# The first layer norm of batches 2 to 7 in an audio encoder layer: statistics and aggregations over three periods in place of two

**Profile.** How to read it: one execution, slowest core, us unless ns; L and a number is a source line. 1 busy time by engine, 2 the same in 40 slices (tenths; PEclk the granted TensorE clock), 3 DMA queues, 4 the chain that set the end, 5 groups by cost and what they waited for, 6 DMA issues and landing times. The chain is left out here.

```text
span 1229.2 us, 35913 instructions
## 1 busy us (share of the span) xinstructions
PE 1143.8 (93%) x13493; PEld 858.8 (70%) x13493; DVE 1130.3 (92%) x1957; ACT 978.4 (80%) x2027; POOL 333.1 (27%) x739
## 2 busy tenths in 40 slices
PE   7898999899999999999999999999999999889897
PEld 4576767677777767776777767776777767666666
DVE  2446999999999999999999999999999999999995
ACT  2354888888888888888888888888888888766775
POOL 2114122511244122521244122521254122311001
PEclk9999999999999999999999999999999999989999
DMA  3001000100001000110011000110011000110000
GB/s 100 29 1 58 17 16 21 59 20 13 21 34 58 18 16 22 60 33 12 21 39 54 18 16 21 60 33 15 19 40 53 18 15 21 59 32 17 17 21 27
DMA packets 36977, 37.61 MB, mean 31 GB/s; under 512 B 5254, under 2 KB 36678, under 8 KB 36806
## 3 DMA queue, kind: packets, MB, share of 16 engines
q1 hardware_dynamic: 36678, 35.21, 8.6%
q10 hardware_dynamic: 128, 0.10, 0.0%
HBM read 22.51 MB, written 12.49 MB: 28 GB/s over the span
## 5 line engine op out<-in xcount | busy, mean ns | idle before, releaser
L738 PE MATMUL pair<-stack 98*128 98x128 bf16 (+1 forms) x3072 | 465.7, 247 | 36.0 <-ACT pen L1285 33.2
L1285 ACT ACTIVATE pen<-pair,top_b 128x746 bf16<-128x746 f32 x384 | 339.3, 884 | 123.5 <-DVE top_b L1480 118.7
L738 PEld LDWEIGHTS pair<-stack 98*128 98x128 bf16 (+1 forms) x3072 | 269.9, 98 | 233.3 <-ACT pen L1285 100.5
L1276 ACT ACTIVATE wT<-pair 128x384 f32<-128x384 f32 x768 | 334.9, 494 | 37.3 <-PE pair L738 36.3
L1480 DVE MAX8 top_b<-rest 128x8 f32<-128x746 f32 x384 | 355.5, 926 | 7.7
L1467 DVE MAX8 top_a<-pair 128x8 f32<-128x746 f32 x384 | 356.3, 928 | 5.3 <-PE pair L738 5.0
L1473 DVE MATCH_REPLACE8 rest<-top_a,pair 128x746 f32<-128x746 f32 x384 | 354.6, 923 | 0.6 <-issue 0.6
L738 PE MATMUL pair<-neg_big,pen 128*128 128x128 bf16 x2304 | 309.7, 220 | 0.0
L738 PEld LDWEIGHTS pair<-neg_big,pen 128*128 128x128 bf16 x2304 | 225.9, 98 | 1.9
L709 POOL CAST shift<-top_a 128x2 bf16<-128x2 f32 x192 | 37.0, 193 | 624.2 <-DVE top_a L1467 495.8
L738 PE MATMUL pair<-W_cols,wo_cols 128*128 128x128 f32 x1084 | 170.5, 288 | 4.8 <-ACT kT L1231 2.7
(11 more groups left out here) (168 smaller groups left out, 1175.5 us busy)
## 6 DMA issues: line engine op xcount, KB each, us to landing
qk_parts<-parts SPq DMA_DIRECT2D x48, 192.0 KB, 2.0
stack<-qk_parts SPq DMA_DIRECT2D x126, 72.0 KB
stack<-qk_parts SPq DMA_DIRECT2D x126, 48.0 KB
stack<-qk_parts SPq DMA_DIRECT2D x126, 24.0 KB
x_sb<-in_x_dram SPq DMA_DIRECT2D x16, 187.5 KB
out_dram<-res SPq DMA_DIRECT2D x7, 320.0 KB
out_dram<-res SPq DMA_DIRECT2D x8, 53.0 KB
W_rows<-in_L_tok_W_dram SPq DMA_DIRECT2D x1, 320.0 KB, 2.9
```

Source lines behind the costliest of these rows:

```text
L738: return nc.tensor.matmul(o, lhsT=l, rhs=r, start=start, stop=stop, skip_group_check=True)
L1276: nc.scalar.activation(wT[:, (i // GROUP) % 2, 3 * f:3 * f + 3, i % GROUP, :], pair[2][:, f, 0:3 * P].rearrange("p (k q) -> p k q", q=P), ...
L1285: nc.scalar.activation(halves(pen[:, s, 0:N]), pair[s][:, :, 0:H2], ACT.Relu, bias=top_b[:, s, 7:8], scale=-1.0).then_inc(s_pen, 1)
```

**Timings so far.**

- median of 3 runs: 1230.06 us (1229.4 to 1231.27)
- the profiled execution: 1230.96 us, span 1229.2 us
- TensorE matmul busy: 1143.8 us (93%)
- VectorE busy: 1130.3 us (92%)
- ScalarE busy: 978.4 us (80%)
- GpSimd busy: 333.1 us (27%)
- `top_a`, L1467, x384: 928 ns each, 5.3 us of idle time before them in all
- `rest`, L1473, x384: 923 ns each, 0.6 us of idle time before them in all
- `top_b`, L1480, x384: 926 ns each, 7.7 us of idle time before them in all

**Reference program.**

```python
h = relu(windows_of_5(x) @ W.T + b)             # x is (8, 750, 128), h is (8, 746, 128)
h = gamma * (h - mean_over_all_tokens) * rsqrt(var + 1e-5) + beta
n = layernorm(h)                                # the first layer norm, per token
h = h + softmax((n @ Wq + bq) * s @ (n @ Wk + bk).T) @ n
y = layernorm(h)                                # the second layer norm
y = y + depthwise_conv3(y) + pos_b
q, k, v = split(y @ qkv_w.T + qkv_b)            # 8 heads of 16
# per head and query: softmax over the 16 largest logits alone, times v
return h + heads @ wo_w.T + wo_b
```

**Patch.** For the fronts of batches 2 to 7 (`fb > 1`) VectorE's twelve small operations of the first layer norm are laid into five slots of the periods at places 2, 4 and 6 (early and late at 2 and 4, early at 6), in place of four slots at places 2 and 4. Its early slot lies between `top_a` and `rest` of the first step, its late slot between `rest` and `top_b` of the second. GpSimd's part for tiles 0 to 2 goes from place 2 to place 4, and that for tiles 3 to 5 from place 4 to place 6. TensorE's jobs keep their places. The front of batch 1 stays as it was. No new function is called.

```diff
--- before.py
+++ after.py
@@ -584,7 +584,8 @@
             pool.wait_ge(s_small, 3)
 
             def front_ops(p, fb):
-                for ln, at, tiles in ((0, STATS1_AT, range(3)), (0, AGGR1_AT, range(3, NT)),
+                for ln, at, tiles in ((0, STATS1_AT if fb == 1 else AGGR1_AT, range(3)),
+                                      (0, AGGR1_AT if fb == 1 else AGGR1_AT + 2, range(3, NT)),
                                       (1, LN2_AT[2], range(3)), (1, LN2_AT[5], range(3, NT))):
                     if p == at:
 
@@ -1421,9 +1422,14 @@
             def early_ops(p, fb):
 
                 if p == STATS1_AT:
-                    statistics(0, range(0, 3), fb)
-                if p == AGGR1_AT:
+                    statistics(0, range(0, 2) if fb > 1 else range(0, 3), fb)
+                if p == AGGR1_AT and fb > 1:
+                    aggregates(0, range(1, 3), fb)
+                    statistics(0, range(3, 5), fb)
+                if p == AGGR1_AT and fb == 1:
                     statistics(0, range(3, NT), fb)
+                if p == AGGR1_AT + 2 and fb > 1:
+                    aggregates(0, range(4, NT), fb)
                 if p in EXP_AT:
 
                     t = EXP_AT.index(p)
@@ -1436,9 +1442,15 @@
 
             def late_ops(p, fb):
 
-                if p == STATS1_AT:
+                if p == STATS1_AT and fb > 1:
+                    statistics(0, range(2, 3), fb)
+                    aggregates(0, range(0, 1), fb)
+                if p == STATS1_AT and fb == 1:
                     aggregates(0, range(0, 3), fb)
-                if p == AGGR1_AT:
+                if p == AGGR1_AT and fb > 1:
+                    statistics(0, range(5, NT), fb)
+                    aggregates(0, range(3, 4), fb)
+                if p == AGGR1_AT and fb == 1:
                     aggregates(0, range(3, NT), fb)
                     if fb == 1:
                         scaled_rows(fb)
```

**Effect.** The edit cost 2.7% of the run time.

The changed kernel takes 1263.97 us (median of 4 runs, 1263.36 to 1264.18), against 1230.23 us before (the median with one more run than in the table above). The ratio is 1.0273, with a 95% interval of 1.026 to 1.0286. That is 33.7 us more, about 5.6 us for each of the six batches whose front was changed. The range of the prediction ended at 1263. The profiled execution took 1263.36 us, with a span of 1261.6 us.

A forecast was written before the change was run, and what follows sets the result against it. VectorE was taken to set the pace: 4.2 us of late scores less 0.1 us gained, about 4.1 us for each of six batches, 25 us in all, made 1255 us, 8 times in 10 between 1248 and 1263.

The forecast's parts named there:

- VectorE's gain is small: In the changed fronts, two of a batch's six aggregations hide between dependent passes, gaining at most 0.1 to 0.2 us.
- GpSimd starts behind `shift` and needs 3.9 us: Tiles 0 to 2: GpSimd ends 3.9 us after place 4's `shift`, transposes 1.6 us late, VectorE waiting 1.0 us.
- The second rows come 4.2 us late in all, and VectorE loses it whole: Tiles 3 to 5: done at 392.0, wanted at 387.78; next period's scores about 4.2 us late, all lost on VectorE.
- The sum: About 4.1 us lost for each of six batches, 25 us in all, giving 1255 us.
- the loss of the granted clock: Slow side: gaps of 3 us in TensorE could cost its granted clock, each batch losing some us more.
- The way to the other side: Waits overlap unseen slack, only hidden aggregations count: 6 times 0.15 us less, 1229.2 us; faster by over 0.2%: 0.03.

**Why the prediction was wrong: the late rows cost what was forecast, the half clock behind them was left out of the sum.**

**The main cause.** The kernel took 1263.97 us in place of 1230.23, 33.7 us more, because GpSimd's two parts of the first layer norm were put one period later, each behind the `shift` that waits for both steps' `top_a`. TensorE then has to wait for the scaled rows `xn` twice in each of six batches, 1.56 and about 3.3 us in batch 3. The scores stand behind that job in TensorE's program, and VectorE, which has no slack, waits for the scores. With GpSimd's parts alone moved and VectorE's order left as it was before, the kernel took 1266.31 us, 36.5 us more than before on the same chip: all of the loss. About 26 us of it are the lateness itself and 7 to 8 us the granted TensorE clock, which falls to half in and behind the waits. With idle matmuls (whose results nobody reads) laid into the waits, which keep the clock at 1.00 in these batches and leave the rows as late as they were, the kernel took 1255.45 us, 26.1 us more than the kernel before on the same chip (1229.33).

**VectorE's gain is small: right.** The prediction allowed 0.1 to 0.2 us a batch for aggregations that hide between two dependent passes. In the front of batch 3 the period at place 2 shrank from 5.95 us (371.81 to 377.76) to 5.82 (376.12 to 381.94 in the changed kernel), the one at place 4 stayed at 5.95, and in the early slot of place 6 two aggregations took no time: from `top_a` to the `rest` that depends on it were 1.09 us (384.80 less 383.71) before and 1.09 (388.98 less 387.89) after. That is 0.13 us a batch, 0.8 us in all.

**GpSimd starts behind `shift` and needs 3.9 us: right.** It was forecast that the first rows would come 1.6 us late and the scores keep VectorE waiting for 1.0 us. TensorE waited 1.56 us and VectorE 0.80. GpSimd's time is mostly the three row scalings, 2.36 us. The Trainium skill, in "GPSIMD Engine Reference", section "Elementwise — side-by-side cycle accounting", gives GpSimd about 2.6 cycles an element where VectorE needs about one, and ties the 2.6 to `tensor_tensor` with its two input tensors. The scaling here reads one tensor: GpSimd took 0.797 us for a tile and VectorE 0.342 us for the same operation in the first batches (66 to 114 us), where it scales the rows itself. GpSimd is the slower one in the trace too, 2.3 times, and the cycles of an element were not measured.

**The second rows come 4.2 us late in all, and VectorE loses it whole: right.** In batch 2, where half clock lengthened neither wait, the waits were 0.83 and 3.45 us, 4.28 together. With the clock held at 1.00 by idle matmuls they were 0.80 and 3.47 in batch 3. With GpSimd's second part alone moved, the first wait was gone, the second was 3.44 us where the clock held, and the kernel took 1259.04 us.

**The sum: wrong, by one term.** The prediction made 25 us of six times 4.1 us, at full clock. It named the loss of the granted clock only as something on the slow side, some us a batch, and priced it at nothing in the likeliest case. The clock fell in or shortly behind the waits of all six batches, twice in two of them, and not only behind gaps of 3 us, as the prediction had it: in batch 2 it fell right behind a wait of 1.59 us. In batch 3 it was 1.00 up to 395 us, then 0.50 until 402, while TensorE had been busy again since 396.3; transposes took 0.87 us in place of 0.52 and scores 0.94 in place of 0.54. VectorE's second wait grew from 3.45 to 4.73 us and a third of 1.22 us came behind it. Over six batches the rows put 8.6 us on it; against the run that keeps the clock up it is 33.7 less 26.1, 7.6 us; with GpSimd's second part alone moved, idle matmuls saved 29.2 less 22.1, 7.1 us. Added to the forecast of 1255, any of these gives 1262 to 1264. The runs give less than the rows at least in part because of one wait outside the six batches: VectorE's wait for scores some 140 us before the end, where the clock falls in every kernel, was 0.17 us in the trace of the changed kernel and 1.90 us in the one with idle matmuls. Over the six batches alone VectorE's waits are 34.3 against 25.9 us, 8.4 apart.

**The way to the other side** was that the rows would be in time and only hidden aggregations count. It needed slack in front of the transposes, and there was none beyond what the sum had taken off.

**What stays open.** The kernel with GpSimd's parts alone moved was 2.3 us slower at the median than the full change, and their runs overlap (1263.62 to 1267.29 and 1263.36 to 1264.18). The spans of their traces differ by 2.8 us (1264.4 and 1261.6). In the six batches VectorE's waits differ by only 0.7 us (35.0 against 34.3), and the regrouping explains 0.8. The largest part lies outside them, in a wait for scores some 140 us before the end:

```profile
1128.01 0.94 DVE L1468 MAX8 top_a<-pair 128x8 f32<-128x746 f32 x1 [2.01 <-PE pair L739]
```

In the trace of the full change this wait is 0.17 us (at 1125.24). The kernel before has it with 2.01 us too (at 1092.87), so it does not come from the change. What decides how much of this fall of the clock reaches VectorE was not tried.

**What to carry to other kernels.**

Before an operation is moved a slot later on a side engine, follow its result to the job that takes it, and look at what stands behind that job in the consumer's program: here a 0.13 us gain on the busiest engine was traded for 4.3 us, since the next scores were queued behind the transposes. Where the sum then opens a wait of some microseconds on TensorE, price half clock behind it as a term of the likeliest case (here 7.6 us on top of 26.1), not only as the slow end of the range. Idle matmuls can hold the clock, but only as many as fit into the waits: 5 and 12 a batch saved 8 us where 10 and 24, too many for waits of 1.56 and 3.31 us, cost 6.

**What the runs showed of the hardware.**

- The granted clock fell to half though TensorE was idle for only part of the time around it, and not always at the same point. In batch 2 of the full change it fell between 248 and 249 us, right behind a wait of 1.59 us (until 247.84). In batch 3 TensorE waited 1.56 us, worked some 3 us and waited 3.31 us, and the clock fell within the second wait. In batch 4 the transposes behind the wait of 3.30 us still ran at full speed (0.52 us); the half clock came only after them and gave VectorE a third wait of 1.22 us. With GpSimd's second part alone moved, half clock came in or right behind the one wait of 3.43 to 3.44 us in each of batches 2 to 6, and not with the one of 3.62 us in batch 7.
- The kernel before has two such falls of its own between 150 and 1180 us. One is in the front of batch 2, from about 246 to 249 us (TensorE was busy for 0.66 us between 245 and 246); VectorE then waited 1.25 us for scores. In the changed kernel with idle matmuls that fit, the granted clock is 1.00 from 245 to 265 us, so this fall is gone. The other is from about 1086 to 1092 us, and VectorE waited 2.01 us. All the other kernels have this one too; the wait behind it was 1.90 and 1.89 us in the two with idle matmuls that fit, 0.17 us in the full change, and none with GpSimd's second part alone moved or with too many idle matmuls. So two kernels can differ by some 2 us outside the batches that were changed.
- An idle f32 matmul of 128x128 by 128 columns took 0.232 us in a long row of them (24 in 5.58 us) and shows as two instructions in the profile.
